# First tile's queries without transfers, reciprocals spread by selecting products, shorter mask, reordered ends

### Which function is being tuned?

```python
# x: (2, 1024, 128), Wq: (128, 16*64), Wkv: (128, 2*64), Wo: (1024, 128), 8 experts of 128x128
mod = (silu(c) @ wmod).reshape(2, 6, 1, -1)
sa, ca, ga, sb, cb, gb = (mod[:, i] for i in range(6))
ga, gb = (sign(g) * max(abs(g), 0.25) for g in (ga, gb))        # sign(0) counts as 1
h = layernorm(x) * (1 + ca) + sa
q, (k, v) = h @ Wq, split(h @ Wkv)                              # 16 heads of 64, one k and one v
q, k = rope(q) * 64 ** -0.5, rope(k)
attn = softmax(where(causal, -big, q @ k.T - rowmax))
x = x + ga * ((attn @ v) @ Wo)
h = layernorm(x) * (1 + cb) + sb
probs = softmax(h @ gate_w.T)                                   # top 2 of 8, not renormalised
x = x + gb * sum_e comb[e] * (h @ expert_w[e].T + expert_b[e])
```

### What does the change do?

It has six pieces. The queries of tile 0 are projected with wq as it is and with a second copy of it whose half heads are exchanged ("back", loaded in pieces of 32 numbers); two products and one sum then leave them in head order, with no transfers. The reciprocals are taken on all 128 columns of the gathered sums, and products with a selecting matrix spread them, in place of two transposes and two copies. The mask's second half is added to half as many columns. The modulation is split into the part that the first tile needs and the rest; loads of wq move from ScalarE's queue to SyncE's. The order at the start changes, and the scaling of wo and the gates come later. At the end the sums of the last part are taken in two halves, and the combination of experts ("mix") is a stage of its own, so that expert products are issued before the weights of the combination are known.

```diff
 def program_order():
-    order = [("mod",), ("stats1", 0), ("stats1", 1), ("norm1", 0), ("norm1T", 0), ("tab", 0), ("kv", 0), ("q", 0, 0),
-             ("q", 0, 1), ("norm1", 1), ("norm1T", 1), ("tab", 1), ("kv", 1), ("q", 1, 0), ("cast", 0)]
+    order = [("silu",), ("stats1", 0), ("mod", 0), ("stats1", 1), ("norm1", 0), ("norm1T", 0), ("tab", 0), ("kv", 0),
+             ("q0", 0), ("norm1", 1), ("q0", 1), ("q0", 2), ("norm1T", 1), ("q0", 3), ("tab", 1), ("cast", 0)]
     order += [("max", 0, m) for m in range(len(max_jobs(0)))]
-    order += [("mT", 0), ("gates",), ("cast", 1)]
+    order += [("q", 1, 0), ("mT", 0), ("kv", 1), ("rope", 1, 0), ("cast", 1)]
...
-        at(before, 2 * p + 2, "sums", p)
-        at(before, 2 * p + 2, "sumT", p)
-        at(after, 2 * p + 2, "rT", p)
+        at(before, 2 * p + 2, "sums", p, 0, 2)
+        at(after, 2 * p + 2, "rT", p, 0, 2)
...
+    at(after, 0, "gates")
-    at(after, 0, "scale_wo")
+    at(after, 1, "scale_wo")
...
-    order += [("norm2", 7), ("sums", 15), ("pv_more", 31, 1), ("norm2T", 7), ("sumT", 15), ("pv_more", 31, 2), ("rT", 15),
-              ("expert", 6, 1), ("wo", 15), ("stats2", 8), ("router", 7)]
-    order += [("top", 7, k) for k in range(TOPS)]
-    order += [("norm2", 8), ("norm2T", 8), ("combT", 7), ("bias", 7), ("router", 8), ("expert", 7, 0)]
-    order += [("top", 8, k) for k in range(TOPS)]
-    return order + [("combT", 8), ("bias", 8), ("expert", 7, 1)]
+    order += [("norm2", 7), ("sums", 15, 1, 2), ("pv_more", 31, 1), ("norm2T", 7), ("pv_more", 31, 2),
+              ("rT", 15, 1, 2), ("pv_more", 31, 3), ("take", 15), ("wo", 15), ("stats2", 8), ("router", 7), ("expert", 6, 1),
+              ("norm2", 8)]
+    order += [("top", 7, k) for k in range(2)] + [("mix", 6, 1, 0, 4)]
+    order += [("top", 7, k) for k in range(2, TOPS)] + [("mix", 6, 1, 4, EXPERTS)]
+    order += [("norm2T", 8), ("combT", 7), ("router", 8), ("bias", 7), ("expert", 7, 0), ("expert", 7, 1)]
+    order += [("top", 8, k) for k in range(4)]
+    for k in range(4):
+        order += [("mix", 7, 0, 2 * k, 2 * k + 2), ("top", 8, 4 + k)]
+    return order + [("combT", 8), ("bias", 8), ("mix", 7, 1, 0, EXPERTS)]
...
+            for h in range(2):
+                sp.dma_start(wq_raw[:, h * BANK:(h + 1) * BANK], wq[:, h * BANK:(h + 1) * BANK])\
+                    .then_inc(loaded[f"wq{h}"], 16)
+            for h in range(2):
+                sp.dma_start(wq_back[:].rearrange("p (n s d) -> p n s d", s=2, d=HALF)[:, :, h, :],
+                             wq.rearrange("p (n s d) -> p n s d", s=2, d=HALF)[:, :, 1 - h, :]).then_inc(loaded["back"], 16)
...
                         for half in range(2):
                             for e in range(2):
-                                at = e * BANK + n * width + width - T
-                                last = nc.tensor.matmul(to[:, at:at + T], ident_half[rows, half, :],
-                                                        mask_half[rows, half, :], start=False, stop=(half == 1))
+                                at = e * BANK + (n + 1) * width
+                                last = nc.tensor.matmul(to[:, at - T + half * DH:at], ident_half[rows, half, :],
+                                                        mask_half[rows, half, half * DH:T], start=False, stop=(half == 1))
...
+                elif name == "q0":                                   # TensorE
+                    for c in range(2):
+                        own = slice((2 * i + c) * T, (2 * i + c + 1) * T)
+                        for s, weights in enumerate((wq_raw, wq_back)):
+                            at = s * BANK + c * 2 * T
+                            last = nc.tensor.matmul(to[:, at:at + 2 * T], weights[:, own], rows, start=True, stop=True)
...
-                elif name == "sumT":
-                    nc.tensor.transpose(to[:, 0:T], sums_sb[:], ident_sb[:]).then_inc(filled, 1)
                 elif name == "rT":
-                    for g in range(2):
-                        for i in range(4):
-                            last = nc.tensor.transpose(to[:, n * T:(n + 1) * T],
-                                                       recips_wide[:, n].rearrange("p e d -> p (e d)"), ident_sb[:])
+                    for i in range(4):
+                        for g in range(g0, g1):
+                            rows = slice(g * DH, (g + 1) * DH)
+                            last = nc.tensor.matmul(to[:, g * BANK + i * T:g * BANK + (i + 1) * T],
+                                                    pick_row[rows, i].rearrange("p e d -> p (e d)"), recips[rows, :],
+                                                    start=True, stop=True)
...
-                elif name == "sums":                                 # ScalarE
-                    nc.scalar.copy(sums_sb[:], from_[:, 0:T]).then_inc(free_of(stage), 1)
-                elif name == "sumT":
-                    nc.scalar.copy(recips_wide[:], recips[:, p % 2].rearrange("p g i e -> p (g i) e")
-                                   .unsqueeze(3).to_broadcast([T, PAIRS, 2, DH])).then_inc(recips_spread, 1)
...
+                elif name == "q0":                                   # VectorE
+                    nc.vector.tensor_tensor(q_cos[:, i % 2], from_[:].rearrange("p (s n t) -> p s n t", s=2, n=4),
+                                            table[:, 0, 0:2, :].unsqueeze(2).to_broadcast([T, 2, 4, T]), ALU.mult)\
+                        .then_inc(free_of(stage), 1)
...
+                elif name == "sums":
+                    nc.vector.reciprocal(recips[rows, :], from_[rows, 0:T]).then_inc(free_of(stage), 1)
...
+                elif name == "q0":                                   # GpSimd
+                    both = q_cos[:, i % 2].rearrange("p s (c b) t -> p s b c t", c=2)
+                    nc.gpsimd.tensor_tensor(qT[:, 0, :, :, i, :], both[:, 0], both[:, 1], ALU.add).then_inc(q_first, 1)
```

More of the change, by code:

```diff
@@ L175, in program_order @@
     at(before, 31, "expert", t, 0)
+    at(before, 31, "mix", t, 0, 0, EXPERTS)
+    at(before, 31, "sums", 15, 0, 1)
+    at(before, 31, "rT", 15, 0, 1)
     for G in range(GROUPS):
@@ L230 @@
 RSTD = {stage: n + 1 for n, stage in enumerate(s for s in ORDER if s[0] in ("stats1", "stats2"))}
-EXPERT = nth("expert")
-Q_SUM = {stage: n + min(n, B) for stage, n in nth("q").items()}
+EXPERT = {stage: n + 1 for n, stage in enumerate(s[:3] for s in ORDER if s[0] == "mix" and s[4] == EXPERTS)}
+Q_SUM = nth("rope")
 def build(nc, x, wq, wkv, wo, gate, expert_w, expert_b, c_t, wmod,
@@ L433, in _ @@
                     table_rows(stage[1] + 2)
-                elif stage[0] == "expert":
-                    store(*stage[1:])
+                elif stage[0] == "mix" and stage[4] == EXPERTS:
+                    store(*stage[1:3])
             for parity in range(2):
@@ L779, in stage_ @@
                     t, b = divmod(p, 2)
-                    act.wait_ge(q_fed[b], 128 * (t + 1))
+                    if p == 0:
+                        for g in range(2):
+                            act.wait_ge(q_first, 2 * g + 2)
+                            nc.scalar.copy(q_r[:, 0, :, 2 * g:2 * g + 2, :], qT[:, 0, 0, :, 2 * g:2 * g + 2, :]).then_inc(q_cast, 1)
+                        return
+                    act.wait_ge(q_fed[b], 128 * t) if t >= 1 else act.wait_ge(q_first, 4)
                     if p >= 2:
@@ L809, in stage_ @@
                     last.then_inc(free_of(stage), 1)
-                elif stage == ("q", 0, 0):
-                    for half in range(2):
-                        act.wait_ge(q_sum, half + 1)
-                        for c in range(2, 4):
-                            turn_heads(act, 0, 0, c, half)
                 elif name == "top" and stage[2] == 5:
@@ L843, in _ @@
                     nc.scalar.activation(mask_half[:], half_f[:, 1], ACT.Copy, scale=-1.0).then_inc(masks_ready, 1)
+                elif stage == ("tab", 1):
+                    for h in range(2):
+                        act.wait_ge(loaded[f"wq{h}"], 16)
+                        nc.scalar.copy(wq_sb[:, 2 * h:2 * h + 2].rearrange("p g s c d -> p g c s d"),
+                                       wq_raw[:, h * BANK:(h + 1) * BANK].rearrange("p (g c s d) -> p g c s d", g=2, c=4, s=2))\
+                            .then_inc(wq_turned, 1)
+                elif stage == ("cast", 1):
+                    for g in range(2):
+                        rows = slice(g * DH, (g + 1) * DH)
+                        last = nc.scalar.copy(pick_row[rows], ident_sb[rows, rows].rearrange("p (e x) -> p x e", e=2)[:, 0:4, :]
+                                              .unsqueeze(3).to_broadcast([DH, 4, 2, DH]))
+                    last.then_inc(pick_ready, 1)
         @block.vector
@@ L1042, in stage_ @@
                         .then_inc(free_of(stage), 1)
[L1043 to L1050 removed]
+                elif name == "mix":
+                    _, t, b, e0, e1 = stage
+                    n = EXPERT[stage[:3]] - 1
```

(8 more changed lines are left out.)

229 lines of the change are left out of this document (111 added, 118 removed).

### What does the profiler show before the change?

One profiled execution on the slowest core, in us unless ns is written; L12 is line 12 of the kernel. 1 busy time (PEld: TensorE's weight loads), 2 busy tenths in 40 slices (PEclk: granted clock), 3 DMA queues, 4 the chain that ended last, 5 costly groups with the idle time before them and its releaser, 6 DMA issues.

```text
span 579.0 us, 12180 instructions
## 1 busy us (share of the span) xinstructions
PE 533.6 (92%) x4980; PEld 397.9 (69%) x4980; DVE 353.5 (61%) x646; ACT 244.6 (42%) x360; POOL 367.6 (63%) x265
## 2 busy tenths in 40 slices
PE   4685969999999999999999999999999999898974
PEld 4573757767677777786777867777777767576741
DVE  2463827767767776766757766866766481644644
ACT  3224334543454354544354533462373364264320
POOL 2326455647657776767779678776986886774410
PEclk9788989999999999999999999999999999999986
DMA  7722012102010201010100100101000000000000
GB/s 201 174 52 55 11 28 57 32 8 56 11 37 6 56 6 37 3 37 6 27 16 2 37 6 10 34 1 28 10 6 7 1 1 1 6 1 6 6 6 9
DMA packets 27014, 15.83 MB, mean 27 GB/s; under 512 B 16584, under 2 KB 22352, under 8 KB 26960
## 3 DMA queue, kind: packets, MB, share of 16 engines
q1 hardware_dynamic: 25232, 13.72, 10.1%
q10 hardware_dynamic: 1728, 1.35, 0.9%
HBM read 5.61 MB, written 1.05 MB: 12 GB/s over the span
## 4 chain that ended last, share of the span: by engine, by line
PE 82%; DVE 8%; POOL 4%; ACT 3%; issue 2%; ACTq 1%; DVEq 0%; POOLq 0%
PE X L491 21%; PE X L466 20%; PE X L460 7%; PE X L512 6%; PE X L682 5%; PE X L637 5%; PE X L581 4%; DVE max_neg L866 3%; PE X L625 2%; PE X L519 2%; PE X L601 2%; PE X L566 1%; PE X L675 1%; POOL q_cos L1179 1%; POOL we_g L1148 1%
## 5 line engine op out<-in xcount | busy, mean ns | idle before, releaser
L1131 POOL TENSOR_TENSOR P_sum<-P_sum,P 128x1024 f32<-128x1024 f32 x74 | 177.2, 2395 | 10.6
L726 ACT ACTIVATE P<-X 128x1024 f32<-128x1024 f32 x144 | 146.8, 1022 | 57.1 <-PE X L466 55.3
L863 DVE TENSOR_REDUCE max_part<-X 128x2 f32<-128x1024 f32 (+3 forms) x108 | 127.2, 1184 | 51.7 <-PE X L519 31.6
L466 PE MATMUL X<-qT,kT 64*128 64x256 f32 x1152 | 150.6, 380 | 0.0
L491 PE MATMUL X<-P,v_sb 128*64 128x256 f32 x1120 | 127.5, 382 | 0.2 <-DVE max_part L863 0.2
L466 PEld LDWEIGHTS X<-qT,kT 64*128 64x128 f32 x1152 | 112.5, 189 | 14.9
L491 PEld LDWEIGHTS X<-P,v_sb 128*64 128x64 f32 x1120 | 77.7, 137 | 42.8 <-issue 4.6
L512 PE MATMUL X<-k_r,q_r 64*128 64x512 f32 (+3 forms) x384 | 91.2, 486 | 0.7 <-ACT q_r L783 0.7
L1121 POOL TENSOR_SCALAR_AFFINE_SELECT P<-P 128x1024 f32<-128x1024 f32 x28 | 30.7, 1095 | 94.9 <-ACT P L726 94.9
L790 ACT COPY o_raw<-X 128x512 f32<-128x512 f32 x32 | 18.8, 587 | 132.0 <-PE X L491 132.0
L1128 POOL TENSOR_TENSOR P_sum<-P 128x1024 f32<-128x1024 f32 x28 | 66.2, 2366 | 11.1 <-ACT P L726 10.2
(11 more groups left out here) (117 smaller groups left out, 558.5 us busy)
## 6 DMA issues: line engine op xcount, KB each, us to landing
qT<-q_cos SPq DMA_DIRECT2D x124, 64.0 KB, 2.0
rows<-sin_k_dram SPq DMA_DIRECT2D x24, 64.0 KB, 2.9
out_dram<-out_sb SPq DMA_DIRECT2D x16, 64.0 KB, 1.5
x_sb<-x_dram SPq DMA_DIRECT2D x2, 384.0 KB, 4.2
rows<-cos_k_dram SPq DMA_DIRECT2D x8, 64.0 KB, 2.3
P<-wq_dram ACTq DMA_DIRECT2D x2, 256.0 KB, 4.7
P<-wo_dram SPq DMA_DIRECT2D x1, 512.0 KB, 5.8
P<-expert_w_dram SPq DMA_DIRECT2D x1, 512.0 KB, 6.6
```

What stands on the lines that cost most here:

```text
L466: last = nc.tensor.matmul(to[:, e * BANK + c * 2 * T:e * BANK + (c + 1) * 2 * T], kT[rows, b, kb * T:(kb + 1) * T], qT[rows, j % 2, b, c, ...
L726: nc.scalar.activation(P[u % RING][:], X[AT["unit", G, i][0]][:], ACT.Exp, scale=SCALE).then_inc(probs, 1)
L863: nc.vector.tensor_reduce(max_part[:, int(c0 > 0), :, i0:i1], chunks, AX.X, ALU.max)\
L1131: nc.gpsimd.tensor_tensor(total, total, P[u % RING][:], ALU.add).then_inc(summed, 1)
```

### What were the times without the change?

| | before |
|---|---|
| median of 3 runs | 581.57 us |
| profiled execution | 581.0 us, span 579.0 us |
| TensorE busy | 533.6 us (92%) |
| TensorE busy from 100 to 520 us | 415.13 of 420 us |
| TensorE busy from 0 to 60 us | 38.9 of 60 us |
| TensorE busy from 560 to 579 us | 10.27 of 19 us |
| GpSimd / VectorE / ScalarE busy | 367.6 / 353.5 / 244.6 us |

### Faster or slower?

New time over old: 1.0074, so slower.

The changed kernel takes 585.1 us (median of 10 runs, 581.42 to 587.78) against 580.75 us for the kernel before, measured with it: ratio 1.0074, 95% interval 1.0047 to 1.0101. It is slower by 0.74%, little but clear of the noise. The profiled execution took 582.62 us, less than the median, so its trace shows less than the whole loss.

A forecast was written before the change was run, and what follows sets the result against it. TensorE was taken to set the time from 100 to 520 us, chains through several engines at both ends. Gains of 7.5, 6 and 6 us, 19.5 together, were shaded for returning waits to 564 us, range 556 to 573.

The forecast's parts named there:

- 7.5 us in the middle: Middle: 6 us from removed transposes of sums and new spreading together, plus 1.5 us from the mask's shorter second half.
- 6 us at the start: Start: no tile 0 transfers, tile 1's projection moved later, wo's scaling behind group 1; counted at 6 us.
- 6 us at the end: End: 3.7 us of expert products hidden while weights are chosen, and some 2 us of earlier router; 6 us together.
- the reciprocals are spread before the last products end: End: reciprocals spread earlier and expert products run while weights are chosen; part of the 6 us there.
- The first scores: Start: they begin at 36.90 us before the change and could come about 5 us earlier.
- its way to slower: Late tables and slow double projection put first scores about 8 us later, buffer rotation adds middle waits; 586 us, chance 0.03.
- tile 1's projection: Start: moved behind the first maxima; with tile 0's transfers gone, first scores could be about 5 us earlier.
- The spreading: Middle: transposes of sums disappear and the ScalarE copy releasing the spreading transposes goes; 6 us for both.
- The wait for ScalarE's wide copy: Middle: the copy that released the spreading transposes, with 2.6 of their 3.4 us of waiting, is gone.
- the removed transposes: Middle: transposes of the sums disappear, 16 of 308 ns, behind 1.2 us of waiting.
- same amount of streaming: Middle: spreading transposes become products with twice the instructions, in two row halves side by side, streaming as much as before.
- The shorter mask: Middle: the second half streams half the columns, a quarter of 36.1 us in overlapping records; weight loads stay; 1.5 us.

### Why was the prediction wrong?

The forecast was 564 us, faster, from three gains: 7.5 us in the middle, 6 us at the start, 6 us at the end. The kernel took 585.1 us, 0.74% more than before. In the traces the end missed its forecast by 9.2 us (3.2 us longer), the start by 9.1 (3.1 us longer) and the middle by 2.9; the main cause of the loss is at the end, where the place of one product cost more than the 0.74%. The step that failed is the same in all three parts: the forecast priced the removed and shortened pieces and did not walk through the new order of stages on TensorE, so it put the waits and the work that the new order adds at nothing. (Times below are taken at the output copies: ScalarE copies each of the 32 groups' attention output once, and the starts of these copies cut the spans at nearly the same points of the work.)

**The end holds the main cause.** The forecast had it that "the reciprocals are spread before the last products end", took this to be free, and counted only what it hides. After the last output copy the gain came nearly as forecast: 20.43 us are left against 26.35 before, 5.9 us less, of which 1.1 us are the last spreading, moved ahead of that copy. But the last group, from the 31st to the 32nd copy, grew from 24.59 to 33.71 us. The change put the product that spreads the first half's reciprocals ahead of the expert and attention products, while VectorE, which takes those reciprocals, was still summing exponentials; TensorE stood 3.24 us, and then ran four expert products in 3.31 us (1.91 before), with a granted clock of 0.57 over that stretch, mostly the lower level of 1.2 GHz. With that one product moved behind the expert products the kernel took 579.0 us, ratio 0.9974, and the last group 29.56 us: more than the whole loss. The split into halves cost most of the rest: with three reorderings of start and end in place, taking sums and spreading whole brought the last group from 29.58 to 26.69 us; a half takes TensorE as long as a whole (1.07 against 1.08 us for the sums, 1.13 against 1.16 us for the spreading). Of the 2.1 us that are left over the kernel before, 1.1 us are the moved spreading and 0.9 us come with the new spreading alone.

**The start, forecast 6 us earlier, was 3.1 us later at the fifth output copy.** The first scores did begin earlier, by 1.5 us and not 5. Four things failed. First, the turned copy of wq, loaded in 128-byte pieces, held the table rows back and TensorE waited 5.0 us for them; with the copy made on the chip the first output copy came at 42.4 us and not 46.1, and the ratio fell from 1.0074 to 1.0029. The forecast named this as its way to slower, and it was real, though it did not put the first scores 8 us later. Second, tile 1's projection, which the forecast counted as moved out of the way behind the first maxima, stood there ahead of the first scores: the maxima were done 3.4 us earlier (31.76 against 35.15 us), and TensorE took the transpose that needs them 2.0 us after that, read from the trace and not tried by itself. Third, the modulation and gates now stood between the first two groups; put one group later, they gave 4.2 us at the second copy, of which 1.4 us stayed at the fifth. With table rows and gates moved on top of the end's repair the kernel went from 579.0 to 574.3 us (ratio 0.9974 to 0.9893). Fourth, and not seen at all: an early start runs into a fixed wait of 4.1 us behind GpSimd's scaling of the expert weights, and into ScalarE's rounding of queries whose transfers the change had moved later. With these moved too the start paid in full: the best version (see the end of this section) has its fifth copy at 82.06 us, 6.2 us ahead of the kernel before, about what the forecast had for the start.

**The middle was mis-sized.** It was to give 7.5 us; from the 5th to the 31st copy it gave 4.6 (2.1 and 2.5). The spreading was to give 6 us. Put alone into the kernel before it gave 2.7 us (577.82, ratio 0.995). The wait for ScalarE's wide copy was read rightly: it was one wait of 2.63 us near the end, and there 2.5 us came back. What did not come is the 4.9 us of the removed transposes: 25 groups gained only 0.8 us, since the selecting products hold TensorE 1.10 us and not 0.93, and VectorE frees their buffer later, so that the next scores start 2.64 and not 2.21 us after the spreading began, as the trace shows; neither was tried by itself. The expected "same amount of streaming" did not hold: the spreading keeps TensorE busy 19.7 us against 17.4. The shorter mask was taken at 1.5 us and is worth 0.8 us: with the full mask back the stretch of 25 groups grew from 413.85 to 414.68 us.

**The sum.** In the profiled execution +3.1 - 2.1 - 2.5 + 9.1 - 5.9 = +1.6 us of span. The median difference, 585.1 - 580.75 = 4.35 us, is larger. The executions that took 586 us and more had a mean granted clock of 0.962, the profiled one 0.973; where the further 2.7 us go in them stays open, since only one execution was traced. The wait at the end is a candidate: two kernels with the same end (one with the full mask, one with the turned copy made on the chip) stood the same 3.24 us in their traces and lost 1.6 us more in the last group (35.28 and 35.35 us) at the lower clock, and moving the spreading product took 1.0% off the time, 5.8 us, where the spans of the traces differ by 4.3 us.

**Near the priced loss by chance.** The forecast's way to slower was 586 us, close to the 585.1 measured. Of its two causes the late tables were there, the added waits in the middle were not, and the largest loss, at the end, stood in neither.

The pieces of the change can carry what was forecast: with table rows, gates, scaling of the expert weights and one rounding moved, the halves at the end joined and the turned copy made on the chip, the kernel takes 564.08 us, ratio 0.97 (0.9676 to 0.9723). That it meets the forecast to 0.1 us is chance, since its parts are not the forecast's: in its trace the start gives 6.2 us, the middle 4.6, and the last two stretches together 1.4.

### What carries over to other kernels?

When engines take stages in one program order, price a reordering by walking TensorE's new order and asking of each stage whether its input is ready by then: one early product that waits for a busy engine stops all work behind it, and here the granted clock fell soon after, which made the work behind it dearer still. Splitting work so that a first half can begin early costs double where the two halves ran side by side. An earlier start can be swallowed by the waits behind it, so look for the next fixed wait (here 4.64 us of GpSimd work ahead of a masked sum) before counting it.

### What did the runs show of the hardware?

- VectorE's reciprocal goes by columns, not by partitions, and is dear: 949 ns for 128 columns and 952 ns for the same on half the partitions, 242 ns for 16 columns.
- In the first 15 us the changed kernel moved 167 GB/s at a DMA share of 0.88, the kernel before 204 GB/s at 0.81: more of the DMA engines' time for fewer bytes, with 20472 and not 16584 packets under 512 bytes in the whole run. The Trainium skill (DMA: Bandwidth & Descriptors, Why small descriptors are slow (HBM only)) names a fixed overhead for each packet; these figures agree. Issuing the two turned loads also kept the queue 3.85 us, the two straight ones 0.91 us.
- A shorter matmul need not be much cheaper: halving the columns of two of every four products of the mask saved 0.8 us over 25 groups, though a quarter of the columns of 36.1 us of records went. That their weight loads pace them was expected and not shown by itself.
- In the kernel before the granted clock reads 1.00 in the first 15 us, yet the four 256-column instructions of the first key projection took 2.08 us there, and the same four 1.13 us at 48.80 us, where it reads 1.00 too. At the start of this trace the durations tell the level, and that reading does not.
- Kernels with the same instructions up to there reached their first output copy at 42.49 and 46.13 us in two profiled executions; the double projection's first 24 instructions took 7.11 us in one and 8.39 us in the other.
